# Attention scores on four column groups, the epilogue one batch later, and a rolled expert loop on TensorE

### What is the reference?

```python
# B=8 batches, S=512 rows, D=512; up to 77 keys per batch, of which a mask keeps some; E=8 experts, FF=2048
n = layernorm(x)
h = tanh((ctx @ Ws)[:, None, :, :] + (n @ W)[:, :, None, :] + b)    # one [S, D] plane per key
rho = einsum('bftd,d->bft', h, w) + (1 - mask) * NEG
att = softmax(rho, axis=-1)
txt_h = einsum('bft,btd->bfd', att, ctx)
x = x + tanh(txt_h @ Wcw.T + bcw) * n + tanh(txt_h @ Wcb.T + bcb)
h2 = layernorm(x)
idx, top_prob = top1(softmax(h2 @ gate_w.T + gate_b))               # one expert per row, capacity 640
x = x + top_prob * keep * (relu(h2 @ w1[idx] + b1[idx]) @ w2[idx] + b2[idx])
```

### What was edited?

In the score loop the folding on VectorE goes away. Each of a key's four tanh chunks has its own matmul with M = 4, and the four outputs start at PSUM partitions 0, 32, 64 and 96; the sum over the four is made when the score rows are transposed, by a matmul with `fold` in place of the identity. The router logits get the same four column groups in plain fp32, in place of three fp32r products. `bankR` is one bank, no longer two. The first feature chunk of the batch after the next is computed inside every turn of the key loop, with the same result each time; the other three chunks follow behind the loop.

Batch loops are unrolled on every engine. The epilogue of batch b, from the softmax sums on, runs during batch b+1, and counts and gates of the experts one batch later still. High parts of the transposed rows and the new x move from ScalarE to VectorE, and the new x overwrites `x_all`, which is also the payload that is dispatched. On TensorE the expert loop takes all four unit pairs in one loop body, with a branch for the first one and a load of the next tile count in every turn.

Of the diff, in this order: the score loop of TensorE, the batch loops of TensorE, ScalarE and VectorE, and TensorE's expert loop.

```diff
             def scores(bb):
-                    pe.wait_ge(s_rfree, kk + bb + 1)
-                    bk = bankR[:, ds(kk % 2, 1), :].rearrange("p a f -> p (a f)")
+                with pe.Fori(0, n) as g:
+                    kk = k0 + g
+                    wait_apart(pe, s_rfree, kk + 1)
                     for t in range(G):
                         wait_apart(pe, s_h, kk * G + t + 1)
-                        pe.matmul(bk, wsel[:, t, :], h_ring[:, t, 0, :], start=(t == 0), stop=False)
-                        wait_apart(pe, s_sum, kk * G + t + 1)
-                        pe.matmul(bk, onesel[:, t, :], partial[:, t % 2, :], start=False,
-                                  stop=(t == G - 1)).then_inc(s_hfree, 1)
-                        if t == 0:
-                            tokens_first(kk + bb, g)
-                tokens_first(k0 + n + bb, n)
+                        for c in range(DC):
+                            ins = pe.matmul(bankR[c * COL:c * COL + G, :], wsel[:, c, t, :], h_ring[:, t, c, :],
+                                            start=(t == 0), stop=(t == G - 1))
+                        ins.then_inc(s_hfree, 1)
+                    if bb + 2 < B:
+                        pe.wait_ge(s_tfree, (bb + 3) * DC)
+                        project_chunk(0)
+                    tokens_first(kk, g)
...
+            for bb in range(B):
+                scores(bb)
+                if 2 <= bb < B - 1:
+                    expert_counts(bb - 2)
+                if bb == B - 1:
+                    expert_counts(B - 2)
+                if bb + 2 < B:
+                    for c2 in range(1, DC):
+                        ins = project_chunk(c2)
+                    ins.then_inc(s_ffull, DC)
+                    logit_products(bb + 2)
+                if bb + 3 < B:
+                    transposed(bb + 3)
+                if bb + 2 < B:
+                    raw_logits(bb + 2)
+                if bb == B - 2:
+                    expert_counts(bb - 1)
+            expert_counts(B - 1)
...
+            for bb in range(B):
+                keys(bb)
+                if 1 <= bb < B - 1:
+                    score_exp(bb - 1)
+                if 2 <= bb:
+                    gate_exp(bb - 2)
+                if bb == B - 1:
+                    gate_exp(B - 2)
+                if bb + 4 < B:
+                    act.wait_ge(s_tfull, (bb + 3) * DC)
+                    normalise(bb + 4)
+                if 1 <= bb < B - 1:
+                    gate_tanh(bb - 1)
+                if bb >= B - 2:
+                    score_exp(bb)
+                    gate_tanh(bb)
+            gate_exp(B - 1)
...
+            for bb in range(B):
+                end = score_rows(bb)
+                if 1 <= bb < B - 1:
+                    attend(ep, bb - 1)
+                if 2 <= bb:
+                    gates_of_experts(bb - 2)
+                if bb == B - 1:
+                    gates_of_experts(B - 2)
+                shift_scores(ep, bb, end)
+                if 2 <= bb < B - 1:
+                    read_counts(bb - 2)
+                if bb == B - 1:
+                    read_counts(B - 2)
+                if bb + 2 < B:
+                    for c in range(DC):
+                        evac_f(bb + 2, c)
+                    logit_evac(bb + 2)
+                if bb + 3 < B:
+                    x_parts(bb + 3)
+                if bb >= B - 2:
+                    attend(ep, bb)
+                if 1 <= bb < B - 1:
+                    second_rows(ep, bb - 1)
+                if bb + 2 < B:
+                    read_raw(bb + 2)
...
+            def expert(e):
+                with pe.Fori(0, NU // 2) as p:
+                    j = e * NU + 2 * p
+                    b = base + 2 * p
+                    up(e, j + 1, 1, n, b)
+                    with pe.If(p < 1):
+                        pe.wait_ge(s_yr, e * NS + 1)
+                        down(j, 0, n, first=True)
+                    with pe.Else():
+                        down(j, 0, n)
+                    e_up = e + (p + 1) // (NU // 2)
+                    n_up = pe.value_load(tiles_ctl[0:1, ds(e_up, 1)], min_val=1, max_val=NS)
+                    up(e_up, j + 2, 0, n_up, b)
...
```

More of the change, by code:

```diff
@@ L36, in xattn_moe_kernel @@
     PAY = D + 4
+    COL = 32
+    RAW = 3
+    assert DC * COL == P and G <= COL
     QF = 2
@@ L65, in xattn_moe_kernel @@
         tiles_ctl = sb("tiles_ctl", [1, E], i32)
-        slot_idx = [sb(f"slot_idx{k}", [P, NI], u32) for k in (0, 1)]
+        slot_idx = sb("slot_idx", [P, B, NI], u32)
         ident = sb("ident", [P, P])
@@ L106, in xattn_moe_kernel @@
         rden = sb("rden", [P, NI])
-        ws_in = sb("ws_in", [P, 2, NI])
-        ws = sb("ws", [P, 2, NI])
+        ws_in = [sb(f"ws_in{k}", [P, 2, NI]) for k in (0, 1)]
+        ws = [sb(f"ws{k}", [P, 2, NI]) for k in (0, 1)]
         lg = sb("lg", [P, NI, E])
[L110 to L113, removed]
+        lgd = [sb(f"lgd{k}", [P, NI, E]) for k in (0, 1)]
+        lraw = [sb(f"lraw{k}", [P, NI, E]) for k in range(RAW)]
+        counts_in = [sb(f"counts_in{k}", [P, 2, NI, E]) for k in (0, 1)]
+        lge = [sb(f"lge{k}", [P, NI, E]) for k in (0, 1)]
         eq = sb("eq", [P, NI, E])
-        onehot = sb("onehot", [P, NI, E])
+        onehot = [sb(f"onehot{k}", [P, NI, E]) for k in (0, 1)]
         top = sb("top", [P, 2, NI])
@@ L185, in xattn_moe_kernel @@
         PS = st.enter_context(nc.psum_tensor("PS", [P, 8, 512], fp32))
[L186 to L190, removed]
+        bankA = [PS[:, q, :] for q in range(DC)]
+        bankP = [PS[:, 4, :], PS[:, 5, :]]
+        bankR = PS[:, 4, :]
+        bankC = PS[:, 5, :]
+        bankT = PS[:, 6, :]
+        bankL = PS[:, 7, :]
         bankY = PS[:, 0:NS, :]
@@ L325, in load_w2, with load_first_weights @@
                              .rearrange("e (g p) d -> p (e g) d", p=P)).then_inc(s_w2[k], 16)
-            def batch(bb, k):
-                sp.wait_ge(s_x2, bb + 1)
[L330 to L338, removed]
+            def load_first_weights():
+                sp.wait_ge(s_zs, B)
+                for k in (0, 1):
+                    load_w1(0, k, k)
+                    load_w2(0, k, k)
+            for bb in range(B):
+                sp.wait_ge(s_x2, bb + 1)
+                sp.dma_start(out[bb].rearrange("(i p) d -> p i d", p=P), x_all[:, bb, :, 0:D]).then_inc(s_store, 16)
+                if bb == B - 2:
+                    load_first_weights()
             def load_rows(e):
@@ L464, in batch @@
                 wait_apart(pool, s_x2, bb + 1)
-                wait_apart(pool, s_slot, bb + 2)
+                wait_apart(pool, s_slot, bb + 1)
                 for i in range(NI):
-                    pool.indirect_dma_start(buf, bass.IndirectOffsetOnAxis(ap=slot_idx[k][:, i:i + 1], axis=0),
-                                            pay[k][:, i, :], None, bounds_check=E * CAP - 1,
+                    pool.indirect_dma_start(buf, bass.IndirectOffsetOnAxis(ap=slot_idx[:, bb, i:i + 1], axis=0),
+                                            x_all[:, bb, i, :], None, bounds_check=E * CAP - 1,
                                             oob_is_err=False).then_inc(s_scat, 16)
[L470 to L481, removed]
+            for bb in range(B):
+                batch(bb)
+            pool.wait_ge(s_store, B * 16)
             with pool.Fori(0, E) as e:
@@ L556, in _, with keys @@
             normalise(2)
+            normalise(3)
             act.wait_ge(s_ctl, 1)
[L559 to L567, removed]
+            def keys(bb):
+                n = act.value_load(ctl[0:1, 0, bb:bb + 1], min_val=1, max_val=NG)
+                k0 = act.value_load(ctl[0:1, 1, bb:bb + 1], min_val=0, max_val=B * NG)
+                act.wait_ge(s_ffree, DC * (bb + 1))
                 with act.Fori(0, n) as g:
@@ L589, in batch @@
[L589 to L598, removed]
@@ L599, in _, with gate_exp @@
-            for k in (0, 1):
-                batch(B - 2 + k, HB_ - 1, k, True)
-            gate_exp(B)
+                    act.activation(ws[bb % 2][:, m, :], ws_in[bb % 2][:, m, :], ACT.Tanh, bias=bc_col[:, m:m + 1]).then_inc(s_ws, 1)
+            def gate_exp(bb):
+                act.wait_ge(s_lgd, bb + 1)
+                act.activation(lge[bb % 2][:, :, :], lgd[bb % 2][:, :, :], ACT.Exp).then_inc(s_lge, 1)
+            for bb in range(B):
[14 more added lines that the diff above has]
+                    gate_tanh(bb)
@@ L963, in _ @@
-            with dve.Fori(0, HB_ - 1) as i:
-                for k in (0, 1):
-                    groups(2 * i + k, k, True)
-                    epilogue(2 * i + k, i, k, False)
-            for k in (0, 1):
-                groups(B - 2 + k, k, k == 0)
-                epilogue(B - 2 + k, HB_ - 1, k, True)
-            gates_of_experts(B, 1)
+                for i in range(NI):
+                    ins = dve.tensor_scalar(x_all[:, bb, i, 0:D], x_all[:, bb, i, 0:D],
```

(150 more changed lines are left out.)

253 lines of the change are left out of this document (101 added, 152 removed).

### Where does the old version spend its time?

The page is one execution under the profiler, slowest core; times in us unless marked ns, Lnnn a source line. Parts: engine busy times, 40 slices in busy tenths (PEclk is TensorE's granted clock), DMA queues, the critical chain, the costliest instruction groups (busy, mean ns, idle before and its releaser), DMA issues.

```text
span 1320.9 us, 20678 instructions
## 1 busy us (share of the span) xinstructions
PE 1190.7 (90%) x5429; PEld 877.4 (66%) x5430; DVE 851.7 (64%) x1651; ACT 612.7 (46%) x977; POOL 132.1 (10%) x222
## 2 busy tenths in 40 slices
PE   6988989898998686199999999999999999999995
PEld 5654343425524321178888899988999899988894
DVE  5927768687787677455665655567744554576864
ACT  2143868677686496133333333245333323334441
POOL 0000112123110320400010010010100010010101
PEclk9988888888888778589999999999999999999998
DMA  9810010101100110632253242253521251153340
GB/s 317 308 56 12 22 41 23 54 10 64 64 0 2 70 52 1 205 114 96 96 171 95 95 137 64 95 183 95 176 83 64 65 182 64 64 180 127 126 129 28
DMA packets 79497, 126.45 MB, mean 96 GB/s; under 512 B 7755, under 2 KB 40651, under 8 KB 79463
## 3 DMA queue, kind: packets, MB, share of 16 engines
q1 hardware_dynamic: 68422, 99.92, 22.9%
q0 software_dynamic: 8336, 26.01, 5.3%
q10 hardware_dynamic: 2704, 0.10, 0.2%
HBM read 91.62 MB, written 37.90 MB: 98 GB/s over the span
## 4 chain that ended last, share of the span: by engine, by line
PE 51%; issue 3%; DVE 2%; DMA 2%; ACT 0%; POOL 0%; DVEq 0%; POOLq 0%; ACTq 0%; SPq 0%
PE PS L1290 26%; PE PS L1339 24%; DMA xin<-dispatched 1%; PE PS L1278 1%; DVE hh L1003 1%; DVE y_out L1046 0%; DVE xl L1023 0%; ACT relu_out L627 0%; POOL out_dram L485 0%; DVE y_out L1033 0%; DMA dispatched<-pay,slot_idx 0%; DVE w2l L994 0%; PE PS L1305 0%; DVE hx L1017 0%; POOL dispatched L467 0%
## 5 line engine op out<-in xcount | busy, mean ns | idle before, releaser
L627 ACT ACTIVATE relu_out<-PS,b1T 128x512 f32<-128x512 f32 (+1 forms) x256 | 137.4, 580 | 432.3 <-PE PS L1290 364.7
L572 ACT ACTIVATE h_ring<-featT,txtT 128x512 f32<-128x512 f32 x400 | 247.7, 708 | 25.9 <-PE PS L1233 25.6
L1290 PE MATMUL PS<-xh,w1h 128*128 (+2 forms) x704 | 234.8, 334 | 9.2 <-DVE xl L1023 5.2
L1003 DVE CAST hh<-relu_out 128x512 fp32r<-128x512 f32 x192 | 82.2, 428 | 249.4 <-ACT relu_out L627 249.4
L1290 PE MATMUL PS<-xh,w1l 128*128 (+2 forms) x704 | 233.9, 332 | 0.0
L1290 PE MATMUL PS<-xl,w1h 128*128 (+2 forms) x704 | 233.7, 332 | 0.0
L1339 PE MATMUL PS<-w2h,hh 128*128 128x512 f32 x506 | 202.9, 401 | 0.0
L1339 PE MATMUL PS<-w2l,hh 128*128 128x512 f32 x506 | 198.1, 391 | 0.0
L1339 PE MATMUL PS<-w2h,hl 128*128 128x512 f32 x506 | 197.6, 391 | 0.0
L1290 PEld LDWEIGHTS PS<-xh,w1h 128*128 128x128 f32 x704 | 133.3, 189 | 19.8 <-issue 12.4
L1290 PEld LDWEIGHTS PS<-xl,w1h 128*128 128x128 f32 x704 | 133.4, 190 | 6.6
(11 more groups left out here) (197 smaller groups left out, 1414.3 us busy)
## 6 DMA issues: line engine op xcount, KB each, us to landing
w1s<-in_L_ffn_w_dram SPq DMA_DIRECT2D x64, 512.0 KB, 4.3
w2s<-in_L_ffn_w_dram SPq DMA_DIRECT2D x64, 512.0 KB, 3.6
dispatched<-blank POOLq DMA_DIRECT2D x1, 10320.0 KB, 32.6
xin<-dispatched SPq DMA_DIRECT2D x7, 1290.0 KB, 7.7
x_all<-in_x_dram SPq DMA_DIRECT2D x8, 1024.0 KB, 16.3
out_dram<-pay SPq DMA_DIRECT2D x8, 1024.0 KB, 5.0
b2wide<-in_L_ffn_b_dram SPq DMA_DIRECT2D x8, 256.0 KB, 8.1
xin<-dispatched SPq DMA_DIRECT2D x5, 258.0 KB, 4.0
```

The source lines that it names most:

```text
L572: ins = act.activation(h_ring[:, t, c, :], featT[k][:, c, :], ACT.Tanh, bias=txtT[:, c, ds(bb, 1), ds(g * G + t, 1)].rearrange("p b t -> p ...
L627: ins = act.activation(relu_out[:, f, cols], src, ACT.Relu, bias=b1T[:, ds(j * QF + f, 1)])
L1003: dve.tensor_copy(high, src).then_inc(s_hh, 1)
L1290: ins = pe.matmul(dst, wt[k][:, c, f * P:(f + 1) * P], xt[:, ds(e % 2, 1), c, a:z].rearrange("p k n -> p (k n)"), start=(c == 0 and m == 0 ...
```

### How fast was the old version?

| what | value |
|---|---|
| time, median of 3 runs | 1318.07 us (1307.99 to 1321.98) |
| profiled execution | 1322.59 us, span 1320.9 us |
| TensorE matmul busy | 1190.7 us, 90% |
| VectorE busy | 851.7 us, 64% |
| ScalarE busy | 612.7 us, 46% |
| GpSimd busy | 132.1 us, 10% |
| mean granted TensorE clock | 0.932 |
| first to last tanh of the key loops | 130 to 518 us |

### What was predicted before the run?

The prediction took ScalarE's tanh passes to bound the loop over keys; cutting each batch's 13 us without tanh to 8 to 9 saves about 35 us, rolled loop plus or minus 5, prelude plus 3: 1,283 us, range 1,240 to 1,335.

### Did it help?

Run time went down by 5.1%.

The changed kernel takes 1245.76 us (median of 4 runs, 1245.48 to 1246.29) against 1315.67 us before (4 runs): a ratio of 0.9488, 95% interval 0.9443 to 0.9533. It is about 70 us faster, twice the 35 us that were forecast.

The account below looks back on a forecast made before the run.

Parts of the forecast that it names:

- the 35 us that were forecast: Over the gaps between batches in the key loop: 13 us become 8 to 9, about 35 us less in all.
- fewer VectorE passes in the key loop lie off the path: Key loop, VectorE: claimed that fewer passes there are off the path; no gain was given for them.
- TensorE's shorter time: Key loop, TensorE: 0.86 us a key if four groups overlap, against 2.83 us of tanh; the open price of the change.
- That the groups overlap: Key loop, TensorE: good overlap of column groups, at six in ten; a key then stays under its tanh time.
- The shifted epilogue: Between batches: with pay and high parts off ScalarE, it leaves about 4 us of ScalarE work per batch.
- this stall: Batch transitions: TensorE's block of 16 to 20 us against 11.3 us of ring cover, 4 to 5 us of stall each.
- The time without tanh: First to last tanh, ScalarE: some 105 us of 388 us are no tanh, 13 us for each of eight batches.
- The clock: TensorE: a lower clock in a less busy loop would eat some of the gain; no size given.
- that case: Key loop: groups overlap only in pairs, 1.7 us a key; TensorE becomes the limit, gain gone, about 1,325 us.
- The small terms: Outside the key loop: the rolled loop of the expert stage plus or minus 5 us, the longer prelude plus 3.
- No overlap at all: Key loop: strongest way to slower, 3.43 us a key, 25 groups at 17 us each beside the blocks, about 1,480 us.

### Why was the prediction wrong?

The direction was right and the size was half of what came: 35 us forecast, 70 us measured (1315.67 to 1245.76 us). In what follows a gap is the time from the last tanh of a batch to the first of the next, a ring wait is ScalarE's wait for a freed slot of the ring of four keys, and column groups are outputs of four columns each that start at different PSUM partitions.

- **The main cause is the column groups.** With them alone, and the epilogue, the loops and ScalarE's work as before, the kernel took 1258.3 us against 1318.0 us: 60 us of the 70. With the old scoring put back into the changed kernel (VectorE folds, two matmuls a key) it took 1364.2 us, 118 us more.
- **The step that failed: that fewer VectorE passes in the key loop lie off the path.** The forecast put their gain at nothing. On the kernel before, with the scores on two column groups, TensorE takes 1.76 us a key, no less than the 1.7 us of the old scoring, and VectorE's three folding passes are gone; the kernel took 1282.9 us, 35 us less. The folding stood between tanh and TensorE. Behind a transition it came after VectorE's other work, while the ring was full, and TensorE, once it had waited for it, ran at a lower clock: 0.54 for 7 us behind one such wait of 1.96 us. Ring waits fell from 25.6 to 5.4 us by it, and the gaps by 17 us. Of these, 9.0 us lie behind the first batch (41.8 to 32.8 us) and 7.4 us behind the seventh (22.4 to 15.0 us): these have four keys only, and all their folding stood in the gap. That VectorE was 64% busy over the whole span told nothing of this.
- **TensorE's shorter time counted as well.** I had it as a condition, not as a gain, since 1.7 us a key is less than the key's tanh. From two column groups to four the time fell by another 24.5 us: what is scored after the last tanh, and the backlog behind TensorE's block, are paid at TensorE's price. That the groups overlap, which I gave six in ten, held fully: 16 matmuls, four keys, took 3.62 us at full clock; less the 1.04 us that the last key takes to its end, that is 0.86 us a key, as much as one matmul alone. Against the 3.43 us a key on one group four gave 4.0x. The Trainium skill ("TensorE: Matmul & The Clock Gate", Part 3, "Measured speedup vs the span model") gives 2.38x for three column tiles. No run here has three.
- **The shifted epilogue, on which the forecast of 35 us rested, brought little.** With the epilogue back in its own batch the kernel took 1250.2 us, 4.5 us more by the medians, and its ratio to the kernel before was the same (0.9493 against 0.9488). The shift cuts the gaps by 30 us, and the ring waits give 27 us back: TensorE's block of chunks, logits and transposes ends no sooner, and the ring holds four keys. I had seen this stall but put it, with the gap, at 8 to 9 us a transition; it measured 15.6 us (69.6 + 39.7 us over seven transitions), from 27 us before. A second stall I had not seen: VectorE copies the first score rows of a batch only behind other work, which now has the high parts (2.5 us) and the new x (1.9 us) from ScalarE in it, and TensorE waited 4.8 us for that copy behind one transition, with the epilogue shifted or not.
- **The time without tanh was mis-sized.** I counted 105 us, as 400 passes of 708 ns in a row taken off a window from 130 to 518 us. That window begins with the second batch and has 384 of the passes, which overlap and kept ScalarE busy for 237.8 us by the row I read; and the waits and work that I listed come to 135 us. The first tanh is at 78.3 us and the last ends at 515.1 us. So it was 436.8 - 247.7 = 189 us, and the first gap alone, which the window left out, was 41.8 us; it is 15.2 us after, with a ring wait of 10.7 us behind it.
- **The clock was named as a loss but not priced.** With the column groups alone the granted clock from 125 to 435 us fell from 0.88 to 0.80. The repeated chunk, which I had counted only as a part of the block, holds it up: computed once behind the loop, the kernel took 1262.8 us, 17 us more, with a granted clock of 0.81 instead of 0.89. So without the repeated chunk the changed kernel was no faster than the kernel before with the column groups alone (1258.3 us); the 12.6 us from there to 1245.8 us appear only with it.
- **With two groups the gain was not gone.** I put that case at about 1,325 us, with TensorE as the limit, though by the same prices a key at 1.7 us stays under its tanh. Two groups on the kernel before took 1282.9 us. The changed kernel was not run with two.
- **The small terms held.** The expert stage took 766.6 us after 766.2 us, within the 5 us given to the rolled loop, and the first tanh came 1.5 us later where I gave 3 us. No overlap at all, which I put at 1,480 us, took 1450.4 us on the kernel before with one group.

What stays open: the work moved from ScalarE to VectorE and the unrolled loops were not run apart. The chunk's 17 us was measured in the final form only; the column groups with the repeated chunk and nothing else were not run. In the 35 us of the folding, one score bank for two and an earlier copy of the score rows may have a part, and the clock has one of unknown size.

### What carries over to other kernels?

An engine that stands between the bound engine and the one that frees its buffers is on the path at every start and end of a run of items, even if its pace is better than the bound engine's. Here taking it out brought 35 us, and moving the work between the runs about 4.5 us, within the noise. Before counting on a shifted epilogue, ask which engine's block ends last between two batches, and which short step on the path will queue behind work that is moved to its engine: a ring of four keys only moves the wait if that block stays. Small outputs on separate column groups are worth trying wherever a contraction is split into chunks that can be summed later. Look at the granted clock when work leaves TensorE: it can take part of the gain back.

### What did the runs show of the hardware?

Four fp32 matmuls (128 rows in, 4 columns out, 512 long) on four column groups took as long as one: 3.62 us for 16 of them at full clock up to the end of the last, 7.04 us for the same 16 on two groups, and 3.43 us a key, 13.7 us for 16, on one.

Added, redundant work made the program faster. In the kernel without the repeated chunk TensorE scored the keys at the end of a batch one by one, with idle gaps of about 0.5 us between them; from 208 to 214 us its granted clock was 0.57, and the same key took 1.89 us instead of 1.04 us, which fits a large part of the stretch at the lower of its two levels, 1.2 instead of 2.4 GHz. The chunk adds 156 matmul records (5953 after 5797), 13 chunks of some 2.9 us (199.72 to 202.58 us for one) in all the kernel, and took 17 us off the time. The Trainium skill ("TensorE: Matmul & The Clock Gate", "Loop structure matters more than you think") says that the loop nest decides whether matmuls stay at the full clock; this pair of runs agrees.

Consecutive tanh passes on ScalarE last 708 ns each but start some 612 ns apart: 80 of them took 49.1 us.
